# The merge of the first block moved from a stage of its own into the column scans

### What is the reference?

```python
def ssm_scan(x, delta, A, B, C, D):
    def step(h, inp):
        xt, dt, Bt, Ct = inp
        A_bar = jnp.exp(dt[:, :, None] * A)
        h = A_bar * h + dt[:, :, None] * Bt[:, None, :] * xt[:, :, None]
        y = jnp.einsum('bdn,bn->bd', h, Ct)
        return (h, y)
    ...
    return jnp.swapaxes(ys, 0, 1) + x * D
...
x_ssm, x_gate = jnp.split(x_flat @ W_in, 2, axis=-1)
x_2d = silu(conv(x_ssm) + conv_b)
y1, y2 = scans along the rows of x_2d, forward and reverse
y3, y4 = scans along its columns, forward and reverse
y_merged = jnp.concatenate([y1, y2, y3, y4], axis=-1).reshape(b, H * W, 4 * D_INNER)
y_merged = y_merged @ W_merge + b_merge
y_gated = y_merged * silu(x_gate)
out = y_gated @ W_out
```

### What does the change do?

The merge stage is gone, and the column scans carry it as a guest. Tile g's merge begins in slot 2g + 16. In that slot (the even one) TensorE makes the two halves of the gate after fills 3 and 5, three groups of transposes after fills 7, 9 and 11, and four of the 16 merge matmuls at the end; in the next slot (the odd one) the other 12, one behind each fill. VectorE gates tile g between its forward and backward scan of slot 2g + 17. The product with `w_out` stands in slot 2g + 18 behind fill 3, so in the next tile's even slot. ScalarE makes silu behind its fifth decay piece and copies the transposes behind drive pieces. All of it goes through one PSUM pair, `bank`, and single buffers. The skip term, which VectorE added on the fly, is now four more matmuls. The three loops peel five trips, and 18 slots are run out behind the last. Loops of all stages are opened for one engine with their jump back announced.

```diff
-def pipeline(eng, body, per_trip, trips, depth):
+def pipeline(eng, body, per_trip, trips, depth, peeled=PEELED):
 
     total = per_trip * trips
-    for trip in range(PEELED):
+    for trip in range(peeled):
         for place in range(per_trip):
             body(Stage(trip, place, per_trip, total))
-    with eng.Fori(PEELED, trips) as trip:
+    with eng.bass.Fori(peeled, trips, engines=[eng.engine], hint_back_edge=True) as trip:
         for place in range(per_trip):
             body(Stage(trip, place, per_trip, total))
     for n in range(depth):
...
+class Merge:
...
+    DIRS = 4
+    BLOCKS = DIRS * DI // 128
+    PAIRS = BLOCKS // 2
+    SHARES = BLOCKS + 2
+    WEIGHTS = 7
+    LOAD_AT = 8
+    STORE_AT = 10
+    BEGIN = 16
+    LAGS = BEGIN + 2
...
+        self.y_in = sb("y_in", [128, SUBS, self.DIRS * DI])
+        self.xs = sb("xs", [CM, SEQ * PADDED])
+        self.xact = sb("xact", [HD, 2, 2, CH])
+        self.gate = sb("gate", [HD, 2, CH])
+        self.y_t = sb("y_t", [128, 2, self.PAIRS, CH])
+        self.gated = sb("gated", [HD, 2, CH])
+        self.out_sb = sb("out_sb", [CM, SEQ * PADDED])
+        self.bank = ctx.enter_context(nc.psum_tensor(f"{tag}_bank", [128, 2, 512], F32))
...
+    def sync_load(self, sp, g, k, b, par, y_stored, per_tile):
+        if k == 0:
+            for stored in y_stored:
+                sp.wait_ge(stored, per_tile * 3 * (b + 1))
+        if since(g, 1):
+            sp.wait_ge(self.tr_ready, g * 2 + g)
+            sp.wait_ge(self.gate_done, g)
+        sp.dma_start(self.xs[:], self.x_dram[b, :, (k * SEQ + 1) * PADDED:((k + 1) * SEQ + 1) * PADDED]).then_inc(self.x_loaded, 16)
+        if since(g, 2):
+            sp.wait_ge(self.merged, g - 1)
+        sp.dma_start(self.xact[:, par], self.scratch["xact"][b, k].rearrange("h p t -> p h t")).then_inc(self.xact_loaded[par], 16)
+        sp.dma_start(self.y_in[:], self.scratch["y"].rearrange("(b k s p) e -> b k p s e", b=IMAGES, k=CHUNKS, s=SUBS)[b, k]).then_inc(self.y_loaded, 16)
+
+    def sync_store(self, sp, g, k, b):
+        sp.wait_ge(self.out_done, g + 1)
+        sp.dma_start(self.x_next[b, :, (k * SEQ + 1) * PADDED:((k + 1) * SEQ + 1) * PADDED], self.out_sb[:]).then_inc(self.stored, 16)
+
...
+    def share(self, pe, par, n):
+        m, j = divmod(n, self.SHARES)
+        to = self.bank[0:HD, m, 0:CH]
+        if j < self.BLOCKS:
+            mm = pe.matmul(to, self.w_merge[:, j, m * HD:(m + 1) * HD], self.y_t[:, j // self.PAIRS, j % self.PAIRS, :], start=(j == 0), stop=False)
+        else:
+            h = j - self.BLOCKS
+            mm = pe.matmul(to, self.w_skip[:, h, m * HD:(m + 1) * HD], self.xact[:, par, h, :], start=False, stop=(h == 1))
+        return mm
+
+    def gate_half(self, pe, h):
+        pe.matmul(self.bank[0:HD, h, 0:CH].rearrange("p (r c) -> p r c", r=SEQ), self.w_gate[:, h * HD:(h + 1) * HD],
+                  self.xs[:].rearrange("p (r w) -> p r w", w=PADDED)[:, :, 1:1 + WW], start=True, stop=True).then_inc(self.gate_ready, 1)
+
+    def tensor(self, pe, s, n):
+        cur, old = s.at(self.BEGIN), s.at(self.BEGIN + 2)
+        if old and old[1] % 2 == 0 and n == 3:
+            g = 2 * old[2] + old[1] // 2
+            pe.wait_ge(self.gated_done, g + 1)
+            for h in range(2):
+                mm = pe.matmul(self.bank[0:CM, 0, 0:CH], self.w_out[:, h, :], self.gated[:, h, :], start=(h == 0), stop=(h == 1))
+            mm.then_inc(self.out_ready, 1)
+        if not cur:
+            return
+        par = cur[1] // 2
+        g = 2 * cur[2] + par
+        if cur[1] % 2 == 0:
+            if n == 3:
+                pe.wait_ge(self.x_loaded, 16 * (g + 1))
+                if since(g, 1):
+                    pe.wait_ge(self.gated_done, g)
+                self.gate_half(pe, 1)
+            if n == 5:
+                if since(g, 1):
+                    pe.wait_ge(self.out_done, g)
+                self.gate_half(pe, 0)
+            if n in (7, 9, 11):
+                pair = (n - 7) // 2
+                if pair == 0:
+                    pe.wait_ge(self.gate_done, g + 1)
+                    pe.wait_ge(self.y_loaded, 16 * (g + 1))
+                else:
+                    pe.wait_ge(self.tr_copied, self.PAIRS * g + pair)
+                for half in range(2):
+                    at = (pair + self.PAIRS * half) * 128
+                    for sub in range(SUBS):
+                        mm = pe.transpose(self.bank[:, half, sub * 128:(sub + 1) * 128], self.y_in[:, sub, at:at + 128], self.ident[:])
+                mm.then_inc(self.tr_ready, 1)
+            if n == 12:
+                pe.wait_ge(self.tr_copied, self.PAIRS * (g + 1))
+                pe.wait_ge(self.xact_loaded[par], 16 * (cur[2] + 1))
+                for share in range(4):
+                    self.share(pe, par, share)
+        elif n < 12:
+            mm = self.share(pe, par, 4 + n)
+            if n == 11:
+                mm.then_inc(self.merged, 1)
+
+    def scalar(self, act, s, n):
+        cur, old = s.at(self.BEGIN), s.at(self.BEGIN + 2)
+        if old and old[1] % 2 == 0 and n == 3:
+            g = 2 * old[2] + old[1] // 2
+            act.wait_ge(self.out_ready, g + 1)
+            if since(g, 1):
+                act.wait_ge(self.stored, 16 * g)
+            act.activation(self.out_sb[:].rearrange("p (r w) -> p r w", w=PADDED)[:, :, 1:1 + WW],
+                           self.bank[0:CM, 0, 0:CH].rearrange("p (r w) -> p r w", w=WW), ACT.Copy).then_inc(self.out_done, 1)
+        if cur and cur[1] % 2 == 0:
+            g = 2 * cur[2] + cur[1] // 2
+            if n == 5:
+                act.wait_ge(self.gate_ready, 2 * g + 2)
+                act.activation(self.gate[:], self.bank[0:HD, :, 0:CH], ACT.Silu).then_inc(self.gate_done, 1)
+                act.preload_act_table_set("natural_log_exp_and_others")
+            if n in (8, 10, 12):
+                pair = (n - 8) // 2
+                act.wait_ge(self.tr_ready, self.PAIRS * g + pair + 1)
+                if since(g, 1) and pair == 0:
+                    act.wait_ge(self.merged, g)
+                act.activation(self.y_t[:, :, pair, :], self.bank[:, :, 0:CH], ACT.Copy).then_inc(self.tr_copied, 1)
+
...
+    def vector_between(self, dve, s):
+        old = s.at(self.BEGIN + 1)
+        if old and old[1] % 2 == 0:
+            g = 2 * old[2] + old[1] // 2
+            dve.wait_ge(self.merged, g + 1)
+            for m in range(2):
+                v = dve.scalar_tensor_tensor(self.gated[:, m, :], self.bank[0:HD, m, 0:CH], self.b_merge[:, m:m + 1], self.gate[:, m, :], ALU.add, ALU.mult)
+            v.then_inc(self.gated_done, 1)
+
...
-def bidir_block(nc, ctx, tag, kind, a_log, consts, scratch, first_dir, operands, project=None):
+def bidir_block(nc, ctx, tag, kind, a_log, consts, scratch, first_dir, operands, project=None, merge=None):
...
+    elif merge:
+        guest = Merge(nc, ctx, tag + "_m", *merge, consts, scratch, ahead[:].rearrange("p c t -> p (c t)"))
     else:
         guest = None
-    LEAD = 3 if guest else 0
+    LEAD = 3 if project else 0
+    DEPTH = Merge.LAGS if merge else 2 * LEAD + 2
+    LOOP = -(-DEPTH // 4)
     HOST = 2 * LEAD
...
-        pipeline(sp, step, CHUNKS, IMAGES, LEAD + 3)
+            if merge:
+                if at := s.at(Merge.LOAD_AT):
+                    guest.sync_load(sp, *at, at[1] % 2, y_stored, 16 * SETS * DIRS)
+                if at := s.at(Merge.STORE_AT):
+                    guest.sync_store(sp, *at)
+
+        pipeline(sp, step, CHUNKS, IMAGES, Merge.STORE_AT if merge else LEAD + 3)
...
-        pipeline(pe, step, 4, TILES // 2, HOST + 2)
+        pipeline(pe, step, 4, TILES // 2, DEPTH, max(PEELED, LOOP))
...
+        if merge:
+            act.wait_ge(guest.edges_set, 1)
...
+            if guest:
+                guest.scalar(act, s, FILLS)
+
+        pipeline(act, step, 4, TILES // 2, DEPTH, max(PEELED, LOOP))
 
     @block.vector
...
-        pipeline(dve, step, 4, TILES // 2, HOST)
+        pipeline(dve, step, 4, TILES // 2, DEPTH, max(PEELED, LOOP))
...
-def merge_block(nc, ctx, tag, x_dram, weights, consts, scratch, x_next):
...
-        bidir_block(nc, ctx, "col", "col", first["a_log"], consts, scratch, 2, operands)
-    with ExitStack() as ctx:
-        merge_block(nc, ctx, "merge", ins["x"], first, consts, scratch, x_mid)
+        bidir_block(nc, ctx, "col", "col", first["a_log"], consts, scratch, 2, operands, merge=(ins["x"], x_mid, first))
...
```

More of the change, by code:

```diff
@@ L673, in vector_between, with __init__, sb, sync_start @@
             dve.tensor_tensor(self.rec[:, :, 2 * REC:3 * REC], self.rest[:], self.rec[:, :, REC:2 * REC], ALU.subtract).then_inc(self.lo_done, 1)
-def bidir_block(nc, ctx, tag, kind, a_log, consts, scratch, first_dir, operands, project=None):
+class Merge:
[8 more added lines that the diff above has]
+    LAGS = BEGIN + 2
+    def __init__(self, nc, ctx, tag, x_dram, x_next, weights, consts, scratch, early):
+        def sb(name, shape, dtype=F32):
```

(130 more changed lines are left out.)

### What does the profiler show before the change?

How to read it: one execution, slowest core, us unless ns; L and a number is a source line. 1 busy time by engine, 2 the same in 40 slices (tenths; PEclk the granted TensorE clock), 3 DMA queues, 4 the chain that set the end, 5 groups by cost and what they waited for, 6 DMA issues and landing times. The chain is left out here.

```text
span 7572.5 us, 178243 instructions
## 1 busy us (share of the span) xinstructions
PE 5674.2 (75%) x69896; PEld 3680.1 (49%) x69896; DVE 6134.5 (81%) x2272; ACT 4612.8 (61%) x6152; POOL 1939.5 (26%) x1025
## 2 busy tenths in 40 slices
PE   7888888888865666666666799899955555555687
PEld 5666666666643444444444455588832222222243
DVE  5999999999997999999999533233359999999654
ACT  5777777777755555555555211177756666666565
POOL 0000000000034888888888100011110000000000
PEclk8999999999987888888888899999967777777788
DMA  3444444444424333333333455334433333333344
GB/s 69 80 78 81 77 84 83 80 79 78 86 54 53 52 54 53 53 51 54 53 52 51 129 165 168 95 103 109 109 76 56 55 55 56 55 56 55 77 117 96
DMA packets 1156801, 584.36 MB, mean 77 GB/s; under 512 B 932337, under 2 KB 1109825, under 8 KB 1146881
## 3 DMA queue, kind: packets, MB, share of 16 engines
q1 hardware_dynamic: 1156096, 574.29, 38.4%
HBM read 363.16 MB, written 211.17 MB: 76 GB/s over the span
## 5 line engine op out<-in xcount | busy, mean ns | idle before, releaser
L835 POOL TENSOR_TENSOR c_diag<-col_c_raw,col_mask 128x96 f32<-128x96 f32 x192 | 1555.3, 8128 | 411.9 <-PE col_p_y L884 333.1
L988 DVE TENSOR_TENSOR_SCAN col_ahead<-col_decay,col_drive 128x4704 f32<-128x4704 f32 x96 | 965.0, 10052 | 33.0 <-ACT col_drive L949 33.0
L1350 DVE TENSOR_TENSOR_SCAN seq_inputs<-seq_decay,seq_inputs 128x1568 f32<-128x1568 f32 x288 | 984.1, 3417 | 3.2
L994 DVE TENSOR_TENSOR_SCAN col_drive<-col_decay,col_drive 128x4704 f32<-128x4704 f32 x96 | 955.9, 9957 | 3.3
L994 DVE TENSOR_TENSOR_SCAN row_drive<-row_decay,row_drive 128x4704 f32<-128x4704 f32 x96 | 957.2, 9970 | 0.2
L988 DVE TENSOR_TENSOR_SCAN row_ahead<-row_decay,row_drive 128x4704 f32<-128x4704 f32 x96 | 954.6, 9944 | 0.0
L946 ACT ACTIVATE col_decay<-col_p_fill,col_neg_a 128x768 f32<-128x768 f32 x576 | 555.2, 1031 | 437.1 <-DVE col_drive L994 375.5
L949 ACT ACTIVATE col_drive<-col_p_fill 128x768 f32<-128x768 f32 x576 | 512.0, 934 | 392.8 <-PE col_p_fill L870 386.5
L946 ACT ACTIVATE row_decay<-row_p_fill,row_neg_a 128x768 f32<-128x768 f32 x576 | 570.6, 1014 | 278.1 <-PE row_p_fill L864 253.0
L1289 ACT ACTIVATE seq_inputs<-seq_p_fill 128x768 f32<-128x768 f32 x576 | 527.3, 915 | 306.6 <-DVE seq_inputs L1350 158.6
L884 PE MATMUL col_p_y<-col_ahead,c_diag 128*32 128x96 f32 x9216 | 458.0, 353 | 312.8 <-DVE col_ahead L988 162.2
(11 more groups left out here) (162 smaller groups left out, 9598.1 us busy)
## 6 DMA issues: line engine op xcount, KB each, us to landing
u_rows<-rec_dram SPq DMA_DIRECT2D x1152, 72.0 KB
merge_y_in<-y_dram SPq DMA_DIRECT2D x48, 1152.0 KB, 5.6
rec_dram<-row_p_rec SPq DMA_DIRECT2D x48, 972.0 KB, 5.5
dt_rows<-rec_dram SPq DMA_DIRECT2D x576, 72.0 KB
u_rows<-u_seq_dram SPq DMA_DIRECT2D x576, 72.0 KB
y_dram<-row_y_sb SPq DMA_DIRECT2D x288, 96.0 KB, 2.2
y_dram<-col_y_sb SPq DMA_DIRECT2D x288, 96.0 KB, 2.2
b_diag<-rec_dram SPq DMA_DIRECT2D x1536, 4.5 KB
```

The lines of the kernel that those rows point to most:

```text
L835: c = pool.tensor_tensor(c_diag[k][:, j::4, j * SEQ:(j + 1) * SEQ], c_raw[k][:, j::4].unsqueeze(2).broadcast_to([128, STEPS // 4, SEQ]), m ...
L988: dve.tensor_tensor_scan(flat(ahead[:]), flat(decay[h][:]), flat(drive[h][:]), 0.0, ALU.mult, ALU.add).then_inc(scanned[0], 1)
L994: dve.tensor_tensor_scan(flat(drive[h][:])[:, back], flat(decay[h][:])[:, back], flat(drive[h][:])[:, back], 0.0, ALU.mult, ALU.add).then_ ...
L1350: v = dve.tensor_tensor_scan(tile, flat(decay[h][:, third * HD // 3:(third + 1) * HD // 3, :]), tile, 0.0, ALU.mult, ALU.add)
```

### How fast was the old version?

| | us |
|---|---|
| median of 3 runs (7570.3 to 7582.04) | 7571.19 |
| the profiled execution, its span | 7574.27, 7572.5 |
| busy: PE, DVE, ACT, POOL | 5674.2, 6134.5, 4612.8, 1939.5 |
| 500 us of column scans (3000 to 3500): DVE, PE, ACT busy, PE clock | 499.13, 328.16, 286.45, 0.84 |
| 250 us of merge (4450 to 4700): DVE, PE, ACT busy, PE clock | 81.81, 250.00, 29.22, 1.00 |
| merge: silu of a half on ScalarE; a table load there | 0.487; 1.283 |

### What was expected?

VectorE's scans were taken as the limit before, 40 us a tile, and program order after, 51.5 us. Terms -600 + 460 + 180 - 15 = +25 us, plus part of some 40 us for the clock, gave 7610 us (7490 to 7700).

### Faster or slower?

The edit cost 1.5% of the run time.

The changed kernel takes 7690.42 us (median of 3 runs, 7688.74 to 7692.63) against 7571.19 us: ratio 1.0153, 95% interval 1.013 to 1.0176. It is slower by 119 us by the medians and by 116 us in the two profiled executions (spans 7688.6 and 7572.5 us).

| stretch | before, us | after, us | difference |
|---|---|---|---|
| start to the end of the last row scan | 2262.95 | 2266.43 | +3.5 |
| from there to the first column scan | 50.8 | 58.9 | +8.1 |
| column scans, first to last | 1916.4 | 2450.0 | +533.6 |
| last column scan to the second projection's first memset | 624.3 | 200.7 | -423.6 |
| from there to the end | 2718.1 | 2712.6 | -5.4 |

The account below looks back on a forecast made before the run.

Parts of the forecast that it names:

- What was removed and what runs out: Behind the last column scan: the merge stage goes, -600 us; eight tiles run out serially at about 23 us each, +180 us.
- The stall: Even slot: TensorE, done by about 5 us, stands until about 11.4 us, its output product waiting for VectorE's gating.
- The even slot's length: Column scans: late output product, gate, silu with table loads, then drive pieces on ScalarE make it 28 us instead of 20.
- the half-speed clock: TensorE behind each stall: a half-speed clock would add some 40 us, named after the sum of +25 us.
- the odd slot at 23.5 us: Column scans: the odd slot, bound by TensorE, takes 23.5 us instead of 20, with merge matmuls at 0.66 us each.
- 460 were forecast: Column scans: 40 tiles meet scans and each takes 11.5 us more, 51.5 us a tile, 460 us in all.
- The jumps: Loops of all stages: announcing their jumps back gives back perhaps 15 us.
- The strongest way to the other side: Column scans: more overlap, 47 us a tile, kernel about 7420 us; chance of faster by over 0.2%: 0.32.

### Why was the prediction right on the direction and wrong on the size?

**The main cause.** The kernel is slower because the product with `w_out` stands behind the fourth fill of the next tile's even slot, while VectorE makes its operand, the gating, only after a forward scan. That scan can begin only when TensorE has ended the slot before, so the product waits up to 6.24 us for the gating, 5.0 us on average, and everything behind it in the even slot comes late: 28.2 us on average from forward scan to forward scan in place of 20. With the gating ahead of the forward scan, and nothing else changed, the even slots fell to 19.85 to 22.27 us between 3,000 and 3,500 us of the profile, and the kernel fell to 7423.74 us, 0.9811 of the kernel before (0.9794 to 0.9828), where the change as made is at 1.0153 (1.013 to 1.0176).

**What was removed and what runs out.** The forecast was that the merge stage of 600 us goes and that eight tiles run out behind the last scan for 180 us. The difference was right: the stretch from the last column scan to the next stage went from 624.3 to 200.7 us, -423.6 where -420 was forecast. Each of the two stretches, with the start of the next stage in it, is longer than its forecast by 21 to 24 us, and that cancels.

**The stall.** Forecast: TensorE stands from about 5 to 11.4 us of the even slot. Measured in one even slot: its second reduce ends at 4.8 us, and the output product begins at 11.05 us. Right.

**The even slot's length.** Forecast 28 us, measured 28.2 on average (27.99 in one profiled slot), but that is in part luck. The forecast put the drive pieces, waiting on ScalarE behind silu and its table loads, as the line that ends last, with TensorE at full clock. That line does end last: VectorE's forward scan waits for the last drive piece. But TensorE's own late work is nearly as long: with silu replaced by a plain copy, so that the loads were gone, the even slots came down by 0.8 us on average and the kernel by some 20 us. And TensorE is slow behind the stall: in that run its granted clock was 0.50 for 6.7 us from the gating on, 1.2 of 2.4 GHz, and in the changed kernel the output product took 2.87 us against 1.53 us with the gating moved. In one of the changed kernel's even slots (from 3578.37 to 3604.89 us) the output product took only 1.53 us, and the slot 26.52 us. So the forecast's 28 us were some 1.5 us too many for an output product at full speed, and the half-speed clock made up for it. The prediction had this clock as some 40 us more at the end of its sum, and took part of it into the answer; it belonged into the 28 us.

The Trainium skill, in "TensorE: Matmul & The Clock Gate", section "What's actually happening", gives the clock two levels, 1.2 GHz after idleness and 2.4 GHz when busy. The 0.50 and 1.00 behind the stall in the run without silu agree. In "ScalarE: Activation LUTs", section "What ACT_TABLE_LOAD costs", it puts a switch to another set at about 2.66 us with a drain; by that an estimate for two switches in 40 tiles is 213 us. The trace shows 1.28 us a load with the next operation 0.02 us behind its end, and without the two loads an even slot was 0.8 us shorter on average; the measurement decides.

**The step that failed: the odd slot at 23.5 us.** It measured 25.30 us in one profiled slot and 25.2 on average, and over 40 tiles that is some 70 us: of the miss of 80 us (7610 forecast, 7690.42 measured) the largest term. With it the column scans grew by 533.6 us where 460 were forecast. The odd slot was rightly said to be bound by TensorE (busy 24.32 of 25.30 us). But a merge matmul was priced at 0.66 us, its price in the merge stage, where such matmuls stand in a row. Alone between short fills it takes 0.82 us at full clock: 12 x 0.16 = 1.9 us. With the twelve put in pairs, the same work, the odd slot fell to 22.93 us and the kernel to 1.0039 of the kernel before (1.0025 to 1.0053). That 1.9 us is so near to the whole excess is in part chance: that slot also has 0.98 us in which TensorE waits for the last copy of the transposes, while its fills and reduces take some 12.2 us at full clock (12 x 0.27 and 6 x 1.50), less than the 13 us that are half of the forecast's 26.

**The jumps.** Forecast -15 us. The stretches that the merge doesn't touch, up to the last row scan and from the second projection on, changed by +3.5 and -5.4 us: no gain of that size. No run had the announced jumps alone, so no run shows this term. The start of the column scans, where the merge's weights are now loaded too, cost another 8.1 us that the sum had left out; no run shows whether these loads are the reason.

**The strongest way to the other side** was that the stall overlaps more and a tile takes 47 us. It did not: a tile took 53.3 us. About 46 us is what a tile takes once the gating is moved (45.4 and 47.0 us in two neighbouring tiles), and the kernel is then at 7423.74 us.

### What carries over to other kernels?

When work is woven into a pipeline, follow each new hand-over from the slot of its maker to the slot of its user, with the position inside the slot: sums that fit (41 us of TensorE's work a tile beside 41 of VectorE's) say little when a user in program order stands ahead of its maker's earliest time. Price a woven operation by how it will stand, alone among others, not by its price in a row; and keep operations of a kind together where the order allows it.

### What was not expected of the hardware?

The 192 building steps of `c_diag` on GpSimd, which do the same work in both kernels, took 8128 ns each in the column scans before and 2690 ns after; GpSimd's busy time fell from 1939.5 to 892.0 us. The lines are from GpSimd's timeline, two of the kernel before and then one of the kernel after. The first is the third and fourth step of a tile together, the second the fourth alone.

```profile
3012.46 20.00 POOL L835 TENSOR_TENSOR c_diag<-col_c_raw,col_mask 128x96 f32<-128x96 f32 x2
...
3022.43 10.03 POOL L835 TENSOR_TENSOR c_diag<-col_c_raw,col_mask 128x96 f32<-128x96 f32 x1
```
```profile
3514.08 6.88 POOL L1037 TENSOR_TENSOR c_diag<-col_c_raw,col_mask 128x96 f32<-128x96 f32 x4 [46.59 <-PE col_p_y L1086]
```

Before, the last step ends at 3032.46, just behind the end of a scan that began at 3022.34 and took 9.96 us, and steps begin at 3012.46 and 3022.43, where scans change: one step for each boundary. After, the scan beside them ends at 3509.86 + 9.96 = 3519.82, VectorE is then idle, and all four are done by 3520.96. So a step seems to get through only where VectorE's scan leaves off; no run took this apart, and neither profile shows TensorE waiting for a step. The Trainium skill, in "GPSIMD Engine Reference", section "Specifications", says that the SBUF interfaces are shared with VectorE, with contention for VectorE's instructions of two SBUF inputs, as the scans are; these rows fit that.
